# Graph passes with the norm's weights and masks in PSUM, attention turned a unit later, weight steps spread, and the first rows on two queues

### What does this kernel compute?

```python
def attention(x, Wq, Wk, Wv, bv, Wo, bo, bias):        # layers 0 and 3; 128 graphs of 64 nodes, D = 384, 12 heads of 32
    q, k, v = heads(x @ Wq.T), heads(x @ Wk.T), heads(x @ Wv.T + bv)
    a = softmax(einsum('bnhd,bmhd->bhnm', q, k) * D ** -0.5 + bias)    # bias: 2 * adj in layer 0, adj in layer 3
    return merged(a @ v) @ Wo.T + bo
# layer 1: the same with weights not transposed, row biases on q and k, no Wo, bias beta * adj, and -9e15 where adj <= 0

def graph_layer(h, wl, b_l, ws, b_s, wr, b_r, g, beta):               # layer 2 applies it twice
    u = jnp.einsum('bid,bjd->bij', h, h) / temper
    a = jax.nn.softmax(u, axis=-1)
    delta = a * adjacency_matrix
    attn = delta / (jnp.sum(delta, axis=-1, keepdims=True) + 1e-10)
    hl = h @ wl.T + b_l
    hs = h @ ws.T + b_s
    hr = h @ wr.T + b_r
    ctx = (jnp.einsum('bij,bjd->bid', attn * upper, hl) + diag_a[..., None] * hs
           + jnp.einsum('bij,bjd->bid', attn * lower, hr))
    mean = ctx.mean(-1, keepdims=True)
    var = ctx.var(-1, keepdims=True)
    o = (ctx - mean) / jnp.sqrt(var + LN_EPS) * g + beta
    return jax.nn.relu(o)

x = _layernorm(x + layer0(x)); x = _layernorm(x + layer1(x))
x = _layernorm(x + graph_layer2(graph_layer1(x))); x = _layernorm(x + layer3(x))
```

### What does the change do?

- `gain` and `shift` of the graph pass are copied once into PSUM, and so are the masks (`held`); both graph passes now do the inner norm by two VectorE operations that read them there. The second pass's `standardise` on ScalarE goes. `relu` and the sum with the residual stay one VectorE operation.
- `wide` is made by four fused VectorE operations, one a unit, in place of two large ones.
- The transposes of a group's attention and ScalarE's copy of them move from the last unit of the group before to the first unit of the group itself. VectorE does its steps 3 and 4 at the end of the last unit, and turns all rows of the group after next in units 1 to 3.
- Weights of the next pass are staged in three SBUF buffers in place of two PSUM banks, in nine units in place of the last eight. GpSimd's order of small norm operations changes.
- At the kernel's start, the first rows are issued before the first matrix, half on SyncE's queue and half on ScalarE's; the other matrices follow in the first pass. GpSimd zeroes `v2` there, in place of VectorE in the opening block, and the weights are turned after the rows.

```diff
         self.s_raw = [nc.alloc_semaphore(f"s_raw{m}") for m in range(4)]
+        self.c_v2 = nc.alloc_semaphore("c_v2")
         self.loads = [0] * 4
         c_const = nc.alloc_semaphore("c_const")
-        c_zero = nc.alloc_semaphore("c_zero")
...
+                for j in parts:
+                    queue.dma_start(self.xa[0][32 * j:32 * j + 32, :, :], spread(first_rows)[0, j]).then_inc(self.s_xa[0], 16)
+                self.load_matrix(queue, 0, first_mat, True, parts)
+
             @block.sync
             def _(sp):
-                self.load(sp, first_mats, first_turned)
+                first(sp, (0, 1))
+
+            @block.scalar
+            def _(act):
+                first(act, (2, 3))
 
             @block.gpsimd
...
-                    nc.vector.memset(self.v2[b][:, :, :, :], 0.0).then_inc(c_zero, 1)
+
+    def load_matrix(self, queue, m, mat, turned, parts=range(4)):
+
+
+
+        if m == 3:
+            queue.dma_start(self.raw[m][:, :, :], mat.rearrange("(t p) n -> p t n", p=P)).then_inc(self.s_raw[m], 16)
+            self.loads[m] += 16
+            return
+        for a in parts:
+            q = slice(32 * a, 32 * a + 32)
+            if turned:
+                part = mat.rearrange("(k c) (a f) -> a c k f", c=32, a=4)[a]
+                queue.dma_start(blocks(self.raw[m])[q, :, :], part).then_inc(self.s_raw[m], 16)
+            else:
+                part = mat.rearrange("(a t r) n -> a r t n", a=4, r=32)[a]
+                queue.dma_start(self.raw[m][q, :, :], part).then_inc(self.s_raw[m], 16)
+            self.loads[m] += 16
 
     def load(self, sp, mats, turned, free=None):
-
-
-
         for m, mat in enumerate(mats):
             if free:
                 free(m)
-            if m == 3:
-                sp.dma_start(self.raw[m][:, :, :], mat.rearrange("(t p) n -> p t n", p=P)).then_inc(self.s_raw[m], 16)
-                self.loads[m] += 16
-                continue
-            for a in range(4):
-                q = slice(32 * a, 32 * a + 32)
-                if turned:
-                    part = mat.rearrange("(k c) (a f) -> a c k f", c=32, a=4)[a]
-                    sp.dma_start(blocks(self.raw[m])[q, :, :], part).then_inc(self.s_raw[m], 16)
-                else:
-                    part = mat.rearrange("(a t r) n -> a r t n", a=4, r=32)[a]
-                    sp.dma_start(self.raw[m][q, :, :], part).then_inc(self.s_raw[m], 16)
-                self.loads[m] += 16
+            self.load_matrix(sp, m, mat, turned)
 
 
 class Feed:
...
+                shared.load_matrix(sp, 3, me.mats[3], False)
             sp.wait_ge(c_zero, 1)
             for odd in range(2):
                 heads = bv.rearrange("(a h o d) -> a h o d", a=1, o=2, d=32)[:, :, odd, :]
...
+                if me.k == 0 and g == 0:
+                    nc.gpsimd.memset(v2[g][:, :, :, :], 0.0).then_inc(shared.c_v2, 1)
                 for t in range(KT):
                     rows_low(g, g, t)
+                if me.k == 0 and g == 1:
+                    nc.gpsimd.memset(v2[g][:, :, :, :], 0.0).then_inc(shared.c_v2, 1)
             pool.wait_ge(s_small, 16 * n_small)
 
             def group(i, pair, par):
...
             if me.k == 0:
-                for step in range(KT):
-                    weight_high(me, step, w_bank(step))
+                shared.load_matrix(act, 2, me.mats[2], True)
             for t in range(KT):
                 rows_high(0, 0, t)
             if me.k == 0:
-                for step in range(KT, steps):
+                for step in range(steps):
                     weight_high(me, step, w_bank(step))
             if row_bias_cols:
+                if me.k == 0 and pos == 6:
+                    act.wait_ge(shared.c_v2, 2)
                 ahead(-1, 1, pos)
                 if pos in (2, 3, 4):
                     rows_high(1, 1, pos - 2)
...
-                for t in range(KT):
-                    weight_turned(me, t, w_bank(t), 4)
-                for t in range(KT):
-                    weight_low(me, t, w_bank(t))
             for t in range(KT):
                 rows_turned(0, 0, t)
             if me.k == 0:
-                for m in (1, 2):
+                for m in range(3):
                     for step in range(m * KT, m * KT + KT):
                         weight_turned(me, step, w_bank(step), 4)
                     for step in range(m * KT, m * KT + KT):
...
         sides = a.sb("sides", [P, GPU, D])
-        gain = a.sb("gain", [P, D])
-        shift = a.sb("shift", [P, D])
+
+        wt = [a.sb(f"wt{b}", [P, D]) for b in range(3)]
...
         diag = [a.sb(f"diag{b}", [P, UNITS]) for b in range(2)]
-        attn = a.sb("attn", [P, UNITS, NODES])
         wide = a.sb("wide", [P, UNITS, 2, NODES])
...
+        held = ps_gain[:, D:].rearrange("p (j c) -> p j c", j=2)
 
         s_edge = [a.sem(f"s_edge{b}") for b in range(2)]
         s_xr = [a.sem(f"s_xr{b}") for b in range(2)]
...
 
-        def next_step(i, s):
-
-            j = (i - groups + 2) * UNITS + s if isinstance(i, int) else -1
-            return () if j < 0 else (7, 8) if j == 7 else (j,)
+        UNIT_OF_STEP = (3, 4, 5, *range(units - 8, units - 2))
+
+        def steps_at(i, s, later):
+
+            if not isinstance(i, int):
+                return ()
+            return tuple(j for j, n in enumerate(UNIT_OF_STEP) if n + later == i * UNITS + s)
 
         block = ctx.enter_context(nc.Block())
 
...
                                  row_biases[m].to_broadcast([NODES, D])).then_inc(s_small, 16)
-            sp.dma_start(gain[:, :], ln_scale.to_broadcast([P, D])).then_inc(s_small, 16)
-            sp.dma_start(shift[:, :], ln_shift.to_broadcast([P, D])).then_inc(s_small, 16)
+            sp.dma_start(wt[0][:, :], ln_scale.to_broadcast([P, D])).then_inc(s_small, 16)
+            sp.dma_start(wt[1][:, :], ln_shift.to_broadcast([P, D])).then_inc(s_small, 16)
             rows_in(2, 0)
             shared.load(sp, nxt.mats, nxt.turned)
 
...
+            def outer_norm(n, b):
+                if inside(n, units) and ends:
+                    rstd(n, b, epst, 17, dve_mv2, pool_ve2, pool_rs2)
+                    nc.gpsimd.tensor_tensor(ln[b][:, 21:22], ln[b][:, 17:18], minus[:, :], ALU.mult).then_inc(pool_nb2, 1)
+                    pool.wait_ge(pool_rs2, n + 1)
+                    pool.wait_ge(pool_nb2, 2 * n + 1)
+                    nc.gpsimd.tensor_tensor(ln[b][:, 21:22], ln[b][:, 21:22], ln[b][:, 20:21], ALU.mult).then_inc(pool_nb2, 1)
+
+            def inner_norm(n, b):
...
                     project(n, i, par, s, SELF)
-                    if isinstance(n, int) and n == 0:
-                        attention_T(0)
-                    if s == 3:
-                        attention_T(i + 1)
+                    if s == 0:
+                        attention_T(i)
 
             over_groups(pe, groups, group)
             ga[0] = groups
...
 
-            def standardise(n, b):
-
-                if inside(n, units) and ends:
-                    act.wait_ge(pool_rs, 2 * (n + 1))
-                    if counted(n - 1):
-                        act.wait_ge(dve_g, n - 1)
-                    nc.scalar.activation(c1[b][:, :], c0[b][:, :], ACT.Identity, bias=ln[b][:, 10:11],
-                                         scale=ln[b][:, 9:10]).then_inc(act_z, 1)
-
             def normed(n, count, b):
                 if inside(n, units) and ends:
-                    act.wait_ge(pool_rs2, 2 * (n + 1))
+                    act.wait_ge(pool_nb2, 2 * (n + 1))
                     if counted(16 * count):
                         act.wait_ge(s_out[b], 16 * count)
                     nc.scalar.activation(yo[b][:, :], c3[b][:, :], ACT.Identity, bias=ln[b][:, 21:22],
                     left_right(n, b, RIGHT)
-                    for step in next_step(i, s):
+                    for step in steps_at(i, s, 1):
                         weight_high(step)
-                    standardise(n - 2, b)
                     normed(n - 4, pair * 4 + 2 * par + s // 2 - 2, b)
+                    relu(n - 2, pair * 4 + 2 * par + s // 2 - 1, b)
                     if ends:
                         act.wait_ge(pe_h, 3 * n + 3)
                         act.wait_ge(dve_dg, i + 1)
@@ -1384,34 +1391,30 @@
                             act.wait_ge(dve_c, n - 1)
                         nc.scalar.activation(hs[b][:, :], ps_h[SELF][:, :D], ACT.Copy,
                                              scale=diag[par][:, s:s + 1]).then_inc(act_h, 1)
-                    relu(n - 2, pair * 4 + 2 * par + s // 2 - 1, b)
-                    if isinstance(n, int) and n == 0:
-                        attention(0, 0, 2)
-                    if s == 3:
-                        attention(i + 1, 1 - par, 2)
+                    if s == 0:
+                        attention(i, par, 2)
 
             over_groups(act, groups, group)
-            standardise(units - 2, 0)
+            normed(units - 4, units // 2 - 2, 0)
```

(181 more changed lines are left out.)

22 lines of the change are left out of this document (6 added, 16 removed).

### What did one profiled run look like?

The page is one execution under the profiler, slowest core; times in us unless marked ns, Lnnn a source line. Parts: engine busy times, 40 slices in busy tenths (PEclk is TensorE's granted clock), DMA queues, the critical chain, the costliest instruction groups (busy, mean ns, idle before and its releaser), DMA issues. The chain is left out here.

```text
span 2724.7 us, 65081 instructions
## 1 busy us (share of the span) xinstructions
PE 2481.2 (91%) x21554; PEld 2121.9 (78%) x21554; DVE 2141.1 (79%) x3539; ACT 1614.8 (59%) x3414; POOL 1973.6 (72%) x2189
## 2 busy tenths in 40 slices
PE   6999999987999999769999979988985899999997
PEld 4888888876877777658888867777774788888886
DVE  4777777774888888868888868888887487878776
ACT  4666766664666556534454446655654566666665
POOL 3888888883777777756666657777775488888886
PEclk9999999997999999879999989999997999999998
DMA  7223232314333333252332253433331322322211
GB/s 131 63 68 73 68 71 68 73 44 78 89 77 78 78 76 78 61 102 68 75 70 65 63 103 81 92 79 79 81 88 50 63 75 67 73 67 66 63 50 50
DMA packets 320602, 200.71 MB, mean 74 GB/s; under 512 B 243426, under 2 KB 320484, under 8 KB 320484
## 3 DMA queue, kind: packets, MB, share of 16 engines
q1 hardware_dynamic: 320484, 199.21, 31.7%
HBM read 136.22 MB, written 62.91 MB: 73 GB/s over the span
## 5 line engine op out<-in xcount | busy, mean ns | idle before, releaser
L476 PE MATMUL l_ps_p<-xT,w 128*128 128x512 f32 x2304 | 593.6, 404 | 71.8 <-POOL xT L399 23.8
L476 PEld LDWEIGHTS l_ps_p<-xT,w 128*128 128x128 f32 x2304 | 425.5, 191 | 167.6 <-issue 42.9
L416 POOL TENSOR_TENSOR l_pr<-l_sc,l_st 128x768 f32<-128x768 f32 x192 | 286.7, 1493 | 176.5 <-DVE l_st L810 176.5
L820 DVE TENSOR_REDUCE l_st<-l_pr 128x12 f32<-128x768 f32 x192 | 182.8, 952 | 242.2 <-ACT l_pr L687 242.2
L1245 PE MATMUL l_ps_h<-second,xT 128*128 128x384 f32 x1728 | 352.4, 356 | 14.5 <-ACT l_hs L1385 13.9
L374 POOL TENSOR_TENSOR v<-v,l_bvs 128x768 f32<-128x768 f32 x192 | 359.9, 1874 | 0.0
L1245 PEld LDWEIGHTS l_ps_h<-second,xT 128*128 128x128 f32 x1728 | 319.8, 200 | 45.7 <-issue 25.8
L1327 ACT ACTIVATE l_hlr<-l_ps_h 64x384 f32<-64x384 f32 x512 | 248.5, 485 | 159.1 <-PE l_ps_h L1245 151.7
L1172 POOL TENSOR_TENSOR l_hlr<-l_hlr,l_sides 128x768 f32<-128x768 f32 x128 | 249.3, 1948 | 124.8 <-ACT l_hlr L1327 121.8
L1245 PE MATMUL l_ps_h<-w,xT 128*128 128x384 f32 x1728 | 324.9, 342 | 2.4 <-DVE l_hs L1479 2.4
L1245 PEld LDWEIGHTS l_ps_h<-w,xT 128*128 128x128 f32 x1728 | 299.6, 189 | 32.6 <-DVE l_hs L1479 21.9
(11 more groups left out here) (143 smaller groups left out, 4765.9 us busy)
## 6 DMA issues: line engine op xcount, KB each, us to landing
rows<-l_yo SPq DMA_DIRECT2D x256, 192.0 KB, 1.9
xa<-rows SPq DMA_DIRECT2D x256, 192.0 KB, 4.3
l_xr<-rows SPq DMA_DIRECT2D x192, 192.0 KB, 2.4
xa<-in_x SPq DMA_DIRECT2D x64, 192.0 KB, 4.3
l_xr<-in_x SPq DMA_DIRECT2D x64, 192.0 KB, 2.4
out<-l_yo SPq DMA_DIRECT2D x64, 192.0 KB, 1.9
l_edge<-in_adj SPq DMA_DIRECT2D x80, 128.0 KB, 2.3
raw<-in_L_gnn_Wq SPq DMA_DIRECT2D x12, 144.0 KB, 5.1
```

The lines of the kernel that those rows point to most:

```text
L416: nc.gpsimd.tensor_tensor(pr[b][:, :, :], sc[b][:, :, :], st[b][:, 0, :].unsqueeze(2).to_broadcast([P, HEADS, NODES]), ALU.subtract).then_ ...
L476: last = nc.tensor.matmul(bank[:, :], W[m][:, l, t, o * P:(o + 1) * P], rows[:, r, t, :], start=c + t == 0, stop=c == 2 and t == KT - 1)
```

### What were the times without the change?

| | us |
|---|---|
| measured time, median of 3 runs | 2723.12 (2722.36 to 2725.31) |
| the profiled execution's own time | 2726.38 |
| its span in the trace | 2724.7 |
| TensorE busy | 2481.2 (91%) |
| VectorE busy | 2141.1 (79%) |
| ScalarE busy | 1614.8 (59%) |
| GpSimd busy | 1973.6 (72%) |

### Faster or slower?

Run time went down by 3.3%.

The changed kernel takes 2633.72 us (median of 4 runs, 2632.67 to 2634.67) beside 2724.22 us for the kernel before on the same chip: ratio 0.9667, 95% interval 0.965 to 0.9683, 90.5 us less. The forecast was 2672 us, with a range from 2655 to 2697.

A forecast was written before the change was run, and what follows sets the result against it. The prediction took TensorE to bound the second graph pass after the change; 38 us from its units, 10 from the start and 3 from ends less copies made 51 us, so 2672 us, range 2655 to 2697.

The forecast's parts named there:

- What bounds the pass: Second graph pass: with VectorE and ScalarE relieved, TensorE should bound this pass too.
- TensorE's wait for `wide`: Second graph pass: attention's transposes wait 26.6 us in twelve groups; moved a unit later, they stand behind another projection.
- What VectorE saves: Second graph pass: two operations reading weights from PSUM replace a multiply and add, 0.8 us less a unit, beside fused `wide`.
- The unit's time: Second graph pass: a unit falls from 7.08 us to 6.4 to 6.5 us; 64 x 0.6 = 38 us.
- The start: Kernel's first microseconds: rows issued first, from two queues, land some 8 us earlier; taken as 10 us.
- Start, ends and copies: Start 10 us, shorter ends of both graph passes about 5 us, copies into PSUM at each pass's start 2 us back.
- The slower case: Both graph passes: PSUM released late, TensorE stalls about 0.5 us in each of 128 units, clock falls: 2737 us; slower 0.04.

### Why was the prediction wrong in its size and in its main cause?

**The main cause.** The larger part of the 90.5 us comes from the second graph pass, where VectorE is held up less by GpSimd. A VectorE operation that reads two large tensors from SBUF did not proceed while a long GpSimd operation that had started first ran: the add of the shift took 0.56 us alone and 1.97 us beside one, and the product that makes `attn` 0.42 us alone and 1.8 us beside a GpSimd addition. With one operand in PSUM the norm's two operations take 593 and 615 ns whether GpSimd runs or not. The changed kernel with the norm's weights and the masks read from SBUF again took 2694.55 us, and its second graph pass 59.0 us more, three quarters of the 79.6 us that this pass had gained. The same kernel with GpSimd's addition cut to 32 of 384 columns, which leaves most of the side biases out, took 2624.06 us in its one run, with all these operands still in SBUF.

The Trainium skill, in "SBUF — State Buffer", section "Who interferes with whom", says that a VectorE instruction with two inputs in SBUF contends with a GpSimd instruction that reads SBUF, and that one with at most one such input, outside the 2-port modes, does not. The traces agree: 1.97 us against 0.56 us for the first kind; for the operation that adds the shift from PSUM 0.615 us in 39 cases with an overlap and in 17 without.

**What bounds the pass: half right.** The forecast named TensorE's wait for `wide`, the masked attention matrix, as the main owner of its idle time, 26.6 us (in eleven groups, where it read twelve), and expected that moving the transposes a unit later would hide it. TensorE does bound the pass now, busy 359.26 of 360 us, but not for that reason. With the transposes moved alone the kernel took 2726.07 us, no faster than before (ratio 1.001), and TensorE waited for VectorE at other places, or for ScalarE behind it: 16.2 us in 300 us for turned rows, 10.9 us for ScalarE's copies. With the transposes moved back in the changed kernel it took 2630.98 us, as fast as with them late, and TensorE waited for `wide` once in 360 us, for 2.7 us. The wait was a symptom of a held-up VectorE; taken away at one place, it came back at others.

**What VectorE saves: the size about right, the reason missed.** It was put at 0.8 us a unit for the norm, and the fused `wide` was left unpriced. In the middle of the pass VectorE was busy 293.44 of 340 us at 7.53 us a unit, 6.50 us, and is busy 318.65 of 360 us at 6.36 us a unit, 5.63 us: 0.9 us less. The norm's pair gave 783 + 1327 - 593 - 615 ns = 0.9 us and the fused `wide` 0.3 us; the residual's operation, still with both tensors in SBUF, takes 1009 in place of 739 ns and gives 0.3 us back. The prediction had the long mean of 1327 ns of the old add before it and counted it as load, without asking why the same kind of operation takes 609 ns with a PSUM operand. That GpSimd holds VectorE up is not among its terms.

**The unit's time: the step that mis-sized the sum.** After the change a unit was expected to take 6.4 to 6.5 us; it takes 6.41 us. The time before was wrong. It was worked out as 340/48 = 7.08 us, with 48 units counted in a stretch of 360 us and 340 us of another. The right quotient is 360/48 = 7.50 us, and from the first to the last unit's context products the pass took 7.62 us a unit. With that, 64 x (7.62 - 6.45) is 75 us in place of 38 (which 0.6 us a unit gave; 7.08 - 6.45 is 0.63 and would give 40); the pass gained 79.6 us, 75.9 of them between these products.

**The last units were slower than the middle.** The 7.08 us were taken from the middle and used for all 64 units. Before, the last seven units, in which the next weights were turned too, took 61.4 us, 8.8 us each, where the others took 7.47; after, with the weight steps spread, the last seven take 47.3 us, 6.8 us each, where the others take 6.37. Beyond the rate of the others that is 9.1 us before and 2.7 us after.

**The start: half right.** The first product was expected 10 us earlier and came 12.1 us earlier, at 11.70 in place of 23.79 us. But the next pass began only 5.9 us earlier. The first attention scores, at 41.80 in place of 47.59 us, already show the whole loss of 6.3 us. After its first 18 products TensorE stood idle 1.51 us for ScalarE's copy of them, which stood behind nine copies of weights, the last of them at 19.14 us; before 33.83 us it waited 1.99 us for ScalarE, which had waited 2.49 us for GpSimd's zeroing of `v2`, now inside the pass. The rest is products that took longer: the first 54 took 15.4 us in place of 14.3, the next 36 took 8.3 us in place of 6.6.

**Start, ends and copies: the sum near, by luck.** They were forecast at 10 + 5 - 2 = 13 us. The stretches outside the second graph pass gave 12.1 us: 5.9 to the first product of the second attention pass, -0.3 in that pass, 4.7 in the first graph pass and 1.8 in the last pass, for which the forecast had nothing. The start gave 4 us less than its term, and the better end of the second graph pass, some 6 us by the rates above, is not in the 12.1 us but in that pass's 79.6 us. What the copies into PSUM cost was not measured by itself.

**The slower case did not come.** It was that VectorE's new order would release PSUM late and stall TensorE about 0.5 us a unit. TensorE is busy 359.26 of 360 us in the second graph pass and 357.47 of 360 us in the first.

**What stays open.** The norm in PSUM without `standardise` gave only 33.1 us of the second graph pass when put alone into the kernel before, 2690.99 us, as `wide` was held up to 2258 ns each time and TensorE waited 18.5 us in 320 us for it. How the other 46.5 us of the pass divide between the fused `wide`, the masks in PSUM, VectorE's order and the spread weight steps was not separated. The masks alone back in SBUF gave 2643.05 us, within the uncertainty of the changed kernel. The parts do not add up one by one: an operation that stays held up before the transposes takes back much of what the others save.

### What carries over to other kernels?

Where the mean duration of a VectorE operation is well above that of its fastest cases, look at what GpSimd does beside it; an operand that never changes, such as norm weights or masks, is cheap to keep in PSUM and takes that operation out of GpSimd's way. A wait that TensorE shows for one tile names the tile, not the cause: where the engine behind it has little slack (VectorE was busy 293.44 of 340 us here), a later place in the queue only moves the wait. It pays only where VectorE is waited for: in the first graph pass the norm's two operations fell from 835 and 1154 ns to 605 and 615 ns as well, but TensorE had been busy 358.64 of 360 us there before, and the pass gained 4.7 us. And a rate must have its count and its time from the same stretch, checked by the distance between equal instructions over the whole pass, the last groups too.

### What did the runs show of the hardware?

- VectorE is held up for the rest of GpSimd's operation, not slowed in proportion: the add that starts at 1802.25 us ends at 1804.33 us, 0.4 us after GpSimd's addition of 2.17 us has ended at 1803.92 us. Alone it takes 0.56 us. All 24 held-up adds between 1680 and 2000 us end 0.41 or 0.42 us after GpSimd's operation, and so do all 28 held-up residual operations after the change (1620 to 1980 us).
- Between a GpSimd operation and a VectorE one with two large operands in SBUF, the one that starts second waited. After the change (1660 to 2000 us) GpSimd's addition averages 2.17 us in the 13 cases where it starts while VectorE's residual operation runs, and 1.84 us in the 40 others.
- A group of four units in the middle of the second graph pass took 30.1 us before on average and 25.4 us after. Of these 4.7 us, 1.7 us are TensorE's busy time, 305.42/340 x 30.1 = 27.0 us before and 359.26/360 x 25.4 = 25.3 us after, and the rest is idle time. The granted clock of TensorE was 0.95 before and 1.00 after, its 2.4 GHz level; one product of 384 columns took 354 ns on average before and 340 ns after.
- The share of idle time alone does not order the granted clocks: the changed kernel with its operands in SBUF had 0.98 with TensorE busy 287.25 of 320 us, and the kernel before 0.95 with it busy 305.42 of 340 us.
